# State-space layer: the states and their products with C share one ring of four chunks, and VectorE works on four states at a time in place in two PSUM banks

## The chip, the cores and the metric

The kernel runs on one core of one Trainium2 chip. The metric is the device time of the core in microseconds (us), median of several runs. The engines named here are TensorE (PE in the profile, PEld for its weight loads), VectorE (DVE), ScalarE (ACT), GpSimd (POOL) and SyncE (SP), which issues the DMAs. Each engine runs its own list of instructions in order, and they wait for one another on semaphores.

## The reference, cut to what matters

The program is a vision tower of several layers in one launch. The change touches one of them, a Mamba layer that is computed once forward and once backward over 8 images of 257 tokens (width 256, inner width 512, 32 states). For one image and one direction:

```
uc    = silu(conv4(x @ Win.T)[:512])
x_dbl = uc @ Wx.T                      # rank 16, B (32), C (32)
dt    = softplus(x_dbl[:16] @ Wdt.T + bdt)
A     = -exp(Alog)                     # 512 x 32
step:   h = exp(dt*A) * h + (dt*uc) * B       # h: 512 x 32, over 257 tokens
        y = sum over the 32 states of h * C
out   = ((y + uc*Dp) * silu(z)) @ Wout.T, layer norm, Wfuse
```

The recurrence for `h` is the heavy part: 512 x 32 rows of 256 steps for each of 16 units (8 images, 2 directions). The last token is computed apart.

## The kernel before, in words

The layer is `section_mamba`. The body of a unit u is cut into 16 chunks n. A chunk is one block j of 128 channels and one quarter q of 8 states (q = n // 4, j = n % 4); its working set is 128 partitions x 8 states x 256 steps. Below a chunk lie four "subs" m of two states each, numbered p = 4n + m. For each sub:

- ACT (`decay`, L2326) makes `da = exp(dt*A)`, one instruction per state, one chunk ahead.
- PE (`spread_b`, L2114) spreads the row B of two states over all partitions into one of the four PSUM banks of `pb`, bank p % 4. It may overwrite a bank when the scan four subs earlier is done.
- DVE (`product`, L2494) multiplies that bank in place by `dt*uc`, 128x512. It is issued one sub ahead of the scan that reads it.
- DVE scans the two states (L2513) into `hs`, 128x512, from `da` and the bank.
- In every chunk of q = 1, 2 and 3 the sub m = 3 is "turned": ACT makes the products transposed (`products`, L2348, tile `tp`), PE turns them into the bank (`turn_products`, L2101), and DVE has no product to do.

After two scans, POOL multiplies the half chunk by C (L2013) from `hs` into a second tile `hc`. Both tiles hold two chunks. DVE may start chunk n when POOL is done with chunk n-2 (semaphore `hc_done`), POOL may start chunk n when PE has read chunk n-2 (`y_free`). PE sums the states (`total`, L2127) into `py`, two chunks later than it spreads: in its iteration (n, m) it first spreads sub 4n+m+2 and then sums sub m of chunk n-2. A copy of the last step (`h_l`, L2012) stands between POOL's two halves.

The order is written out by hand in the four `body` functions. Between the chunks of unit u stand the preparations of unit u+1 and the output of unit u-1. Those that matter here:

- PE: `outward` (L2138) in chunk 5, `project` 4 to 7 (L2058) at (6,1), (6,2), (7,0) and (7,1), `b_c_rank` at (8,0), `turn_steps` at (0,1) and (0,3).
- ACT: `take_z` after the decays of n = 6 takes projections 4 to 7 and ends with Silu over `uc` (L2259) and a table load (L2260); the decays of chunk 8 come next, in n = 7.
- POOL: `last_token` after chunk 0, `last_gate` in chunk 2, convolution taps (L1935) after chunks 3 and 4, the softplus parts (L1949 to L1960) after chunks 11, 12 and 13.
- DVE: `out_chunk` (L2466) in chunks 0 and 2, `out_last` (L2471) in chunk 2, `scale` in chunk 11, `add` in chunk 13.

Of the kernel before, what the change touches and what calls it, by code (L numbers as in the profile page):

```python
# [1781 lines left out]
def section_mamba(nc, k, con, dirs, bfuse, normed=0):  # L1782
# [6 lines left out]
    L = T - 1  # L1789
    open_section(nc, k, "mamba")  # L1790
    with ExitStack() as ctx:
# [83 lines left out]
        with nc.Block() as block:  # L1875
# [43 lines left out]
            def _(pool):  # L1919
# [77 lines left out]
                def body(u, v, d, before, after):  # L1997
                    scanned, summed = Turn(u, SUB, 4), Turn(u, NCH, 2)
                    for n in range(NCH):
                        q, j = n // DJ, n % DJ  # L2000
                        if j == 0:
                            pool.wait_ge(s["c_odd" if q % 2 else "c_even"], Turn(u, 32)(16 * (q // 2 + 1)))
                        for half in range(2):
                            part_ = slice(4 * half, 4 * half + 4)
                            pool.wait_ge(s["b_free"], scanned(4 * n + 2 * half + 2))
                            if half == 0:
                                pool.wait_ge(s["y_free"], summed(n - 1))
                            settle(pool, k)
                            if (n, half) == (2, 1) and before is not None:
                                last_gate(u - 1, 1 - v)  # L2010
                            if half:
                                nc.gpsimd.tensor_copy(h_l[:, v, j, q * NQ_:(q + 1) * NQ_], hs[:, n % 2, :, L - 1])  # L2012
                            nc.gpsimd.tensor_tensor(hc[:, n % 2, part_], hs[:, n % 2, part_], cb[:, q % 2, part_, :], ALU.mult).then_inc(s["hc_done"], 1)  # L2013
# [225 lines left out]
            def _(act):  # L2239
# [99 lines left out]
                def products(u, v, q, o, free):  # L2339

                    if o == 0:
# [4 lines left out]
                    st = q * NQ_ + 2 * TM + o  # L2346
                    for h in range(2):
                        ins = nc.scalar.activation(tp[:, TURNED.index(q) % 2, o, h, :], dtut[:, h, :], ACT.Copy, scale=bt[:, v, h, st:st + 1])  # L2348
                    if o:
                        ins.then_inc(s["tp_in"], 1)  # L2350
# [88 lines left out]
            def _(dve):  # L2439
# [55 lines left out]

                def body(u, v, d, before, after):
                    for n in range(NCH):
                        for m in range(4):
                            p = 4 * n + m
                            if p + 1 < SUB:  # L2500
                                if not turned(p + 1):
                                    product(u, v, p + 1)
                            elif after is not None:
                                product(u + 1, 1 - v, 0)
                            if m == 0:
                                dve.wait_ge(s["hc_done"], Turn(u, 2 * NCH, 16)(2 * n - 2))
                            dve.wait_ge(s["da_done"], Turn(u, SUB)(p + 1))
                            if turned(p):
                                dve.wait_ge(s["b_done"], Turn(u, SUB)(p + 1))
                            else:  # L2510
                                dve.wait_ge(s["b_set"], Turn(u, made(SUB - 1))(made(p)))
                            two = lambda ap: ap.rearrange("p s t -> p (s t)")
                            nc.vector.tensor_tensor_scan(two(hs[:, n % 2, 2 * m:2 * m + 2, :]), two(da[:, n % 2, 2 * m:2 * m + 2, :]), two(pb[:, p % 4]), 0.0, ALU.mult, ALU.add).then_inc(s["b_free"], 1)  # L2513
# [1059 lines left out]
```

## Time and profile before

| | |
|---|---|
| median of 3 runs | 3731.81 us (3726.15 to 3732.51) |
| profiled execution | 3738.08 us |
| its span | 3736.3 us |
| the layer in the trace | about 1163 to 2997 us |
| share of the span | PE 85%, DVE 67%, ACT 55%, POOL 51% |
| granted TensorE clock | 0.941 on average |

The span is the time from the first to the last instruction. The shares are averages over layers with different limits; in the 120 us from 2220 to 2340, which lie inside the layer, PE is busy 104.44 us, DVE 112.48, ACT 91.32 and POOL 107.12, at a granted clock of 1.00. In a timeline row the first number is the start, the second the time until the end of the last instruction of the row, and the bracket is the idle time of the engine before it and what ended it. Consecutive instructions of DVE may overlap by their ends, so the distance from start to start can be less than the duration.

### The profile page before, as it was taken

How to read it: one execution, taken by the hardware profiler on the slowest of the kernel's cores; microseconds unless marked ns; L12 is line 12 of the kernel's file. 1: busy time of each engine (PE TensorE's matmuls, PEld its weight loads, DVE VectorE, ACT ScalarE, POOL GpSimd, SP SyncE). 2: the span in 40 equal slices, each digit the busy share in tenths (PEclk: the TensorE clock that was granted, in tenths of full speed). 3: DMA queues.
4: the chain of work that ended last, by engine and by line, in shares of the span. 5: the costliest groups of instructions: out<-in, count | busy, mean ns of one | idle time of the engine just before them, and what ended most of it. 6: DMA issues, size and time to landing. Idle time of an engine off the chain costs nothing. (4 is left out here: it accounts for less than half of the span.)

```text
span 3736.3 us, 61028 instructions
## 1 busy us (share of the span) xinstructions
PE 3177.2 (85%) x19916; PEld 2391.4 (64%) x19916; DVE 2509.6 (67%) x3780; ACT 2060.3 (55%) x4490; POOL 1907.3 (51%) x1672
## 2 busy tenths in 40 slices
PE   0959989989986889888888888898888887999957
PEld 0649976668974566666666666666665665666544
DVE  6351126653126999999999999999999833666541
ACT  0232225551226778777777778777777433666522
POOL 0013312200315898898888898988898600000024
PEclk9779989999997999999999999999999997999965
DMA  3039930012951111111111111111111000000036
GB/s 104 1 122 332 334 112 2 2 42 104 331 200 64 35 36 46 36 35 47 35 49 46 35 37 35 47 35 35 36 46 35 23 12 15 2 2 2 1 96 200
DMA packets 134796, 262.22 MB, mean 70 GB/s; under 512 B 13792, under 2 KB 106328, under 8 KB 123960
## 3 DMA queue, kind: packets, MB, share of 16 engines
q1 hardware_dynamic: 124568, 230.99, 18.8%
q0 software_dynamic: 9888, 27.01, 2.2%
q8 instruction: 175, 2.87, 0.3%
q14 instruction: 165, 1.35, 0.1%
HBM read 233.42 MB, written 24.55 MB: 69 GB/s over the span
## 5 line engine op out<-in xcount | busy, mean ns | idle before, releaser
L2013 POOL TENSOR_TENSOR ssm_hc<-ssm_hs,ssm_cb 128x1024 f32<-128x1024 f32 x512 | 1205.3, 2358 | 178.0 <-PE ssm_py L2127 157.9
L2513 DVE TENSOR_TENSOR_SCAN ssm_hs<-ssm_da,ssm_pb 128x512 f32<-128x512 f32 x1024 | 1222.0, 1208 | 96.0 <-POOL ssm_hc L2013 91.3
L2127 PE MATMUL ssm_py<-ssm_hc,ident 128*128 128x256 f32 x4096 | 1069.2, 384 | 39.2 <-POOL ssm_hc L2013 39.2
L2326 ACT ACTIVATE ssm_da<-ssm_dt,ssm_an 128x255 f32<-128x255 f32 x2048 | 863.8, 498 | 194.1 <-DVE ssm_hs L2513 155.5
L2127 PEld LDWEIGHTS ssm_py<-ssm_hc,ident 128*128 128x128 f32 x4096 | 709.8, 192 | 119.4 <-POOL ssm_hc L2013 47.2
L2494 DVE TENSOR_TENSOR ssm_pb<-ssm_pb,ssm_dtu 128x512 f32<-128x512 f32 x832 | 563.7, 678 | 49.1 <-PE ssm_pb L2114 25.6
L2114 PE MATMUL ssm_pb<-ssm_bst,ssm_eyeb 96*128 96x256 bf16 x1664 | 327.9, 279 | 140.3 <-DVE ssm_hs L2513 121.8
L2114 PEld LDWEIGHTS ssm_pb<-ssm_bst,ssm_eyeb 96*128 96x128 bf16 x1664 | 133.1, 99 | 346.2 <-DVE ssm_hs L2513 248.7
L3353 DVE TENSOR_TENSOR moe_hid<-moe_pu,moe_actg 128x512 f32<-128x512 f32 x71 | 49.1, 692 | 349.1 <-PE moe_pu L2988 349.1
L2988 PEld LDWEIGHTS moe_pu<-moe_xt,moe_up 128*128 128x128 f32 x2272 | 266.8, 193 | 6.4 <-ACT moe_xt L3113 3.0
L2988 PE MATMUL moe_pu<-moe_xt,moe_up 128*128 128x128 f32 x2272 | 267.8, 277 | 1.8 <-ACT moe_xt L3113 1.8
L2858 POOL DMA_INDIRECT moe_xr<-moe_x_dram,moe_rowx x71 | 69.0, 971 | 334.1 <-PE ln_ps L2975 180.0
L1662 DVE TENSOR_REDUCE duo_mxr<-duo_pairs 128x4 f32<-128x1024 f32 x128 | 156.7, 1224 | 101.8 <-PE duo_pairs L1400 76.7
L1570 ACT ACTIVATE duo_ex<-duo_pairs 128x1024 f32<-128x1024 f32 x128 | 131.0, 1023 | 98.0 <-PE duo_pairs L1400 97.9
L2101 PE MATMUL ssm_pb<-ident,ssm_tp 128*128 128x128 f32 x768 | 119.7, 279 | 47.7 <-ACT ssm_tp L2348 34.4
L1396 PE MATMUL duo_pairs<-duo_k,duo_q 32*128 32x256 f32 x1024 | 151.5, 413 | 9.0 <-DVE duo_mxr L1662 3.7
L1400 PE MATMUL duo_pairs<-duo_q,duo_k 32*128 32x256 f32 x1024 | 145.0, 399 | 1.2 <-ACT duo_ex L1570 1.1
L2101 PEld LDWEIGHTS ssm_pb<-ident,ssm_tp 128*128 128x128 f32 x768 | 92.4, 142 | 80.1 <-DVE ssm_hs L2513 52.4
L2058 PE MATMUL ln_ps<-x,ssm_win 128*128 (+1 forms) x512 | 134.7, 387 | 4.0 <-DVE x L351 1.8
L3003 PE MATMUL ln_ps<-moe_down,moe_hid 128*128 128x256 f32 x568 | 134.5, 380 | 1.1 <-ACT moe_yo L3134 1.1
L2864 POOL DMA_INDIRECT moe_y_dram<-moe_yo,moe_rowy x71 | 70.2, 988 | 118.9 <-ACT moe_yo L3134 118.9
L2348 ACT ACTIVATE ssm_tp<-ssm_dtut,ssm_bt 128x512 f32<-128x512 f32 x192 | 125.2, 708 | 0.0
(591 smaller groups left out, 5195.8 us busy)
## 6 DMA issues: line engine op xcount, KB each, us to landing
moe_up<-in_moe_up SPq DMA_DIRECT2D x72, 1024.0 KB, 6.1
ssm_cb<-ssm_c_dram SPq DMA_DIRECT2D x64, 1024.0 KB, 5.6
moe_down<-in_moe_down SPq DMA_DIRECT2D x72, 512.0 KB, 7.1
sw_wt<-in_sw_w SPq DMA_DIRECT2D x64, 192.5 KB
moe_x_dram<-moe_tok SPq DMA_DIRECT2D x32, 128.0 KB
moe_yg<-moe_y_dram SPq DMA_DIRECT2D x16, 256.0 KB, 3.3
tok_w<-in_wd SPq DMA_DIRECT2D x4, 576.0 KB, 12.8
out<-h SPq DMA_DIRECT2D x1, 2056.0 KB, 6.4
```

What stands on the lines that cost most here:

```text
L1396: ins1 = nc.tensor.matmul(dst1[:, o, at], q[r, b1, t * P:t * P + P], kk[r, b1, a, 0:256], start=True, stop=True)
L1400: ins2 = nc.tensor.matmul(dst2[:, o, at], kk[r, b2, a, t * P:t * P + P], q[r, b2, 0:256], start=True, stop=True)
L1662: released(nc.vector.tensor_reduce(mxr[:, u % 2, a, 2 * jp:2 * jp + 2, :], bank("s1", u, a, jp).rearrange("p o (t s) -> p o t s", t=2), AX ...
L2013: nc.gpsimd.tensor_tensor(hc[:, n % 2, part_], hs[:, n % 2, part_], cb[:, q % 2, part_, :], ALU.mult).then_inc(s["hc_done"], 1)
L2058: ins = nc.tensor.matmul(pm[:, n % 2, 0:T], w_in[:, c, n * P:n * P + P], row, start=(c == 0), stop=(c == C - 1))
L2101: ins = nc.tensor.transpose(pb[:, p % 4, o, h * P:h * P + P], tp[:, TURNED.index(q) % 2, o, h, j * P:j * P + P], k.ident[:])
L2114: ins = nc.tensor.matmul(pb[:, p % 4, o, :], one_state(st), bst2[:, v, 0:L], start=True, stop=True)
L2127: ins = nc.tensor.matmul(sums(j), k.ident[:], hc[:, n % 2, st, :], start=False, stop=(q == QN - 1 and st == NQ_ - 1 and j % 2 == 1))
L2326: ins = nc.scalar.activation(da[:, n % 2, 2 * m + o, 1:L], dt2[:, v, j, 1:L], ACT.Exp, scale=a_n[:, d, j, st:st + 1])
L2494: nc.vector.tensor_tensor(b2, b2, dtu2[:, v, j:j + 1, 0:L].broadcast_to([P, 2, L]), ALU.mult).then_inc(s["b_set"], 1)
L2513: nc.vector.tensor_tensor_scan(two(hs[:, n % 2, 2 * m:2 * m + 2, :]), two(da[:, n % 2, 2 * m:2 * m + 2, :]), two(pb[:, p % 4]), 0.0, ALU.m ...
L2988: ins = nc.tensor.matmul(pu[:, b % 2, g, j * P:j * P + P], up[:, b % WR, c, g * HID + j * P:g * HID + j * P + P], xt[:, b % 2, c, :], star ...
```

## The change

1. `hs` becomes a ring of four chunks (`RING = 4`), and `hc` goes. POOL multiplies in place in `hs`. DVE may start chunk n when PE has summed chunk n-4 (`y_free`); POOL no longer waits for PE, and DVE no longer for POOL.
2. POOL waits until both halves of a chunk are scanned (`scanned`), copies the last step first, waits for its own copy (`h_kept`), and then multiplies both halves.
3. The unit of work of DVE is a pair r of subs, four states, 128x1024 over two banks of `pb`. The product of a pair is issued right before its scan, which waits for it. PE's spread of a pair waits for the scan of the pair r-2; `b_done` comes once per pair.
4. The turned work is now the second pair of each chunk of q = 1 and q = 3 (8 of 32 pairs) instead of one sub of each chunk of q = 1, 2 and 3 (12 of 64 subs). ACT's `products` are four instructions at n = 1, 2, 8 and 10 instead of two at n = 1 (twice), 5, 7, 9 and 10.
5. `last_gate` moves from the middle of POOL's chunk 2 to before its chunk 3.

```diff
-        hs = sb("hs", [P, 2, NQ_, L])
-        hc = sb("hc", [P, 2, NQ_, L])
+        hs = sb("hs", [P, RING, NQ_, L])
...
-        TM = 3
-        TURNED = (1, 2, 3)
+        PAIRS = SUB // 2
+        TURNED = (1, 3)
...
-        def turned(p):
-            return p % 4 == TM and p // 4 // DJ in TURNED
+        def turned(r):
+            return r % 2 == 1 and r // 2 // DJ in TURNED
...
+                        pool.wait_ge(s["scanned"], scanned(2 * n + 2))
+                        if n == 3 and before is not None:
+                            last_gate(u - 1, 1 - v)
+                        settle(pool, k)
+                        nc.gpsimd.tensor_copy(h_l[:, v, j, q * NQ_:(q + 1) * NQ_], hs[:, n % RING, :, L - 1]).then_inc(s["h_kept"], 1)
+                        pool.wait_ge(s["h_kept"], Turn(u, NCH)(n + 1))
                         for half in range(2):
...
+                            part_ = hs[:, n % RING, 4 * half:4 * half + 4, :]
+                            nc.gpsimd.tensor_tensor(part_, part_, cb[:, q % 2, 4 * half:4 * half + 4, :], ALU.mult).then_inc(s["hc_done"], 1)
...
+                    r = p // 2
+                    if p % 2 == 0 and (r >= 2 or not (isinstance(u, int) and u == 0)):
+                        pe.wait_ge(s["scanned"], Turn(u, PAIRS)(r - 1))
...
-                    pe.wait_ge(s["b_free"], Turn(u, SUB, 4)(p - 3))
...
-                    ins.then_inc(s["b_done"], 1)
+                    if p % 2:
+                        ins.then_inc(s["b_done"], 1)
...
-                        if n == 1:
-                            for o in range(2):
-                                products(u, v, 1, o, Turn(u, SUB)(0) if before is not None else None)
-                        if n in (5, 7):
-                            products(u, v, 2, n // 2 - 2, Turn(u, SUB)(0) if before is not None else None)
-                        if n in (9, 10):
-                            products(u, v, 3, n - 9, Turn(u, SUB)(32))
+                        if n in (1, 2):
+                            products(u, v, 1, n - 1, Turn(u, PAIRS)(0) if before is not None else None)
+                        if n in (8, 10):
+                            products(u, v, 3, n // 2 - 4, Turn(u, PAIRS)(PAIRS // 2))
...
+                    b4 = pb[:, at:at + 2].rearrange("p g s t -> p (g s) t")
+                    nc.vector.tensor_tensor(b4, b4, dtu2[:, v, j:j + 1, 0:L].broadcast_to([P, 4, L]), ALU.mult).then_inc(s["b_set"], 1)
+
+                def scan(u, r):
+
+                    n, half = r // 2, r % 2
+                    if half == 0 and (n >= RING or not (isinstance(u, int) and u == 0)):
+                        dve.wait_ge(s["y_free"], Turn(u, NCH, 2)(n - RING + 1))
+                    dve.wait_ge(s["da_done"], Turn(u, SUB)(2 * r + 2))
+                    if turned(r):
+                        dve.wait_ge(s["b_done"], Turn(u, PAIRS)(r + 1))
+                    else:
+                        dve.wait_ge(s["b_set"], Turn(u, made(PAIRS - 1))(made(r)))
+                    steps = pb[:, 2 * half:2 * half + 2].rearrange("p g s t -> p (g s t)")
+                    four = lambda ap: ap[:, 4 * half:4 * half + 4, :].rearrange("p s t -> p (s t)")
+                    nc.vector.tensor_tensor_scan(four(hs[:, n % RING]), four(da[:, n % 2]), steps, 0.0, ALU.mult, ALU.add).then_inc(s["scanned"], 1)
```

How the instructions stand on the engines. On DVE, at the start of the first unit, product and scan of a sub before (the product of the next sub stands ahead of a scan):

```order
L2494 TENSOR_TENSOR ssm_pb<-ssm_pb,ssm_dtu 128x512 x2
L2513 SCALAR_TENSOR_TENSOR ssm_hs<-ssm_da,ssm_pb 128x512
L2494 TENSOR_TENSOR ssm_pb<-ssm_pb,ssm_dtu 128x512
L2513 SCALAR_TENSOR_TENSOR ssm_hs<-ssm_da,ssm_pb 128x512
L2494 TENSOR_TENSOR ssm_pb<-ssm_pb,ssm_dtu 128x512
```

and now, at the same place:

```order
L2491 TENSOR_TENSOR ssm_pb<-ssm_pb,ssm_dtu 128x1024
L2505 SCALAR_TENSOR_TENSOR ssm_hs<-ssm_da,ssm_pb 128x1024
L2491 TENSOR_TENSOR ssm_pb<-ssm_pb,ssm_dtu 128x1024
L2505 SCALAR_TENSOR_TENSOR ssm_hs<-ssm_da,ssm_pb 128x1024
L2491 TENSOR_TENSOR ssm_pb<-ssm_pb,ssm_dtu 128x1024
```

Half as many instructions of twice the size, and no second product ahead of the first scan. On PE, the stretch of the first unit from `project` 5 at (6,2) to `project` 7 at (7,1), before:

```order
L2058 MATMUL ln_ps<-x,ssm_win 128x257 x2
L2114 MATMUL ssm_pb<-ssm_bst,ssm_eyeb 128x256 x2
L2127 MATMUL ssm_py<-ssm_hc,ident 128x256 x2
L2114 MATMUL ssm_pb<-ssm_bst,ssm_eyeb 128x256 x2
L2127 MATMUL ssm_py<-ssm_hc,ident 128x256 x2
L2058 MATMUL ln_ps<-x,ssm_win 128x257 x2
L2101 MATMUL ssm_pb<-ident,ssm_tp 128x128 x4
L2127 MATMUL ssm_py<-ssm_hc,ident 128x256 x2
L2058 MATMUL ln_ps<-x,ssm_win 128x257 x2
```

and now:

```order
L2056 MATMUL ln_ps<-x,ssm_win 128x257 x2
L2114 MATMUL ssm_pb<-ssm_bst,ssm_eyeb 128x256 x2
L2128 MATMUL ssm_py<-ssm_hs,ident 128x256 x2
L2098 MATMUL ssm_pb<-ident,ssm_tp 128x128 x4
L2128 MATMUL ssm_py<-ssm_hs,ident 128x256 x2
L2056 MATMUL ln_ps<-x,ssm_win 128x257 x2
L2098 MATMUL ssm_pb<-ident,ssm_tp 128x128 x4
L2128 MATMUL ssm_py<-ssm_hs,ident 128x256 x2
L2056 MATMUL ln_ps<-x,ssm_win 128x257 x2
```

One more group of four transposes stands in place of a spread in each chunk of q = 1; the totals still stand between the spreads. On POOL, three chunks of the first unit before:

```order
L2012 COPY ssm_hl<-ssm_hs 128x8
L2013 TENSOR_TENSOR ssm_hc<-ssm_hs,ssm_cb 128x1024 x2
L2012 COPY ssm_hl<-ssm_hs 128x8
L2013 TENSOR_TENSOR ssm_hc<-ssm_hs,ssm_cb 128x1024 x2
L2012 COPY ssm_hl<-ssm_hs 128x8
```

and now:

```order
L2007 COPY ssm_hl<-ssm_hs 128x8
L2011 TENSOR_TENSOR ssm_hs<-ssm_hs,ssm_cb 128x1024 x2
L2007 COPY ssm_hl<-ssm_hs 128x8
L2011 TENSOR_TENSOR ssm_hs<-ssm_hs,ssm_cb 128x1024 x2
L2007 COPY ssm_hl<-ssm_hs 128x8
```

The rows read alike, but the two products between copies were the second half of one chunk and the first of the next, and are now the two halves of one chunk.

## Rows read from the trace of the kernel before

**Rows 1.** Busy us (instructions) of PE, PEld, DVE, ACT, POOL; PE clock, DMA.
```profile
2220.00:2340.00 120.00, 104.44 (x541) 79.11 (x540) 112.48 (x133) 91.32 (x207) 107.12 (x80) 1.00 0.15 45
```

**Rows 2.** Waits in the layer, DVE then POOL: us, times, longest.
```profile
DVE ssm_hs L2513 <- POOL ssm_hc L2013: 91.3, 46, 2.7
...
POOL ssm_hc L2013 <- PE ssm_py L2127: 157.9, 87, 5.7
```

**Rows 3.** Timeline of DVE, first unit: start us, us, engine, line, operation.
```profile
1180.09 1.21 DVE L2513 TENSOR_TENSOR_SCAN ssm_hs<-ssm_da,ssm_pb 128x512 f32<-128x512 f32 x1
1181.22 0.67 DVE L2494 TENSOR_TENSOR ssm_pb<-ssm_pb,ssm_dtu 128x512 f32<-128x512 f32 x1
1181.80 1.21 DVE L2513 TENSOR_TENSOR_SCAN ssm_hs<-ssm_da,ssm_pb 128x512 f32<-128x512 f32 x1
```

**Rows 4.** Timeline of DVE in the next layer.
```profile
3016.97 0.70 DVE L351 TENSOR_TENSOR x<-x,ln_rstd 128x514 f32<-128x514 f32 x1 [1.51 <-ACT ln_rstd L335]
3017.70 0.69 DVE L2627 TENSOR_REDUCE ada_pool<-x 128x2 f32<-128x514 f32 x1
...
3035.62 1.23 DVE L2634 TENSOR_TENSOR ada_hid<-ada_hid,ada_gcol 128x1028 f32<-128x1028 f32 x1
```

**Rows 5.** Timeline of DVE in one typical unit: chunk 0, an `out_chunk`, 8, next 0.
```profile
2190.16 1.22 DVE L2513 TENSOR_TENSOR_SCAN ssm_hs<-ssm_da,ssm_pb 128x512 f32<-128x512 f32 x1 [2.67 <-POOL ssm_hc L2013]
...
2193.01 0.40 DVE L2466 TENSOR_TENSOR ssm_zs<-ssm_zs,ssm_py 128x256 f32<-128x256 f32 x1
...
2246.02 1.22 DVE L2513 TENSOR_TENSOR_SCAN ssm_hs<-ssm_da,ssm_pb 128x512 f32<-128x512 f32 x1
...
2303.20 1.22 DVE L2513 TENSOR_TENSOR_SCAN ssm_hs<-ssm_da,ssm_pb 128x512 f32<-128x512 f32 x1 [2.49 <-POOL ssm_hc L2013]
```

**Rows 6.** Timeline of POOL, same unit: chunk 14, a gate, 3, 5, 11, 14.
```profile
2185.16 2.34 POOL L2013 TENSOR_TENSOR ssm_hc<-ssm_hs,ssm_cb 128x1024 f32<-128x1024 f32 x1
...
2212.35 0.20 POOL L1995 TENSOR_TENSOR ssm_zs<-ssm_zs,ssm_yl 128x4 f32<-128x4 f32 x1 [0.18 <-POOL ssm_yl L1992]
...
2216.61 2.35 POOL L2013 TENSOR_TENSOR ssm_hc<-ssm_hs,ssm_cb 128x1024 f32<-128x1024 f32 x1 [1.61 <-PE ssm_py L2127]
...
2234.82 2.36 POOL L2013 TENSOR_TENSOR ssm_hc<-ssm_hs,ssm_cb 128x1024 f32<-128x1024 f32 x1 [0.33 <-POOL ssm_e L1935]
2237.12 0.20 POOL L2012 COPY ssm_hl<-ssm_hs 128x8 f32<-128x8 f32 x1
2237.27 4.67 POOL L2013 TENSOR_TENSOR ssm_hc<-ssm_hs,ssm_cb 128x1024 f32<-128x1024 f32 x2
...
2270.93 2.37 POOL L2013 TENSOR_TENSOR ssm_hc<-ssm_hs,ssm_cb 128x1024 f32<-128x1024 f32 x1
...
2298.27 2.34 POOL L2013 TENSOR_TENSOR ssm_hc<-ssm_hs,ssm_cb 128x1024 f32<-128x1024 f32 x1
```

**Rows 7.** Timeline of PE: outward of chunk 5, projections 6 and 7, later.
```profile
2223.11 0.39 PE L2114 MATMUL ssm_pb<-ssm_bst,ssm_eyeb 96*128 96x256 bf16 x2
2223.34 0.67 PE L2124 MATMUL ssm_py<-ssm_uc,ssm_skip 128*128 128x256 f32 x2
2223.85 1.02 PE L2127 MATMUL ssm_py<-ssm_hc,ident 128*128 128x256 f32 x4
2224.71 1.03 PE L2138 MATMUL ln_ps<-ssm_zs,ssm_wout 128*128 128x257 f32 x4
...
2239.05 1.03 PE L2058 MATMUL ln_ps<-x,ssm_win 128*128 x4
2239.91 0.60 PE L2101 MATMUL ssm_pb<-ident,ssm_tp 128*128 128x128 f32 x4
2240.35 1.03 PE L2127 MATMUL ssm_py<-ssm_hc,ident 128*128 128x256 f32 x4
...
2249.57 0.65 PE L2101 MATMUL ssm_pb<-ident,ssm_tp 128*128 128x128 f32 x4 [2.33 <-ACT ssm_tp L2348]
```

**Rows 8.** Timeline of ACT, the decays of chunk 8.
```profile
2244.93 3.29 ACT L2326 ACTIVATE ssm_da<-ssm_dt,ssm_an 128x255 f32<-128x255 f32 x8
```

More of the change, by code:

```diff
@@ L1789, in section_mamba @@
     L = T - 1
+    RING = 4
     open_section(nc, k, "mamba")
@@ L1824, in section_mamba @@
         names = ("w_first w_in w_ready eye_set rates in_back out_back proj_done proj_free lead uc_done xd_done xd_out part_set part_cut stacked last_bc last_out rate_l decay_l sum_l y_last z_last dt_done "
-                 "dt_free dt_exp dt_set crow_in c_out c_even c_odd dtut_done dtut_in tp_in b_done b_free da_done b_set hc_done y_free ys_done o_done o_out "
-                 "sqd var std scaled normed f_done f_out conv_link soft_link soft_low soft_top last_link act_head act_tail").split()
+                 "dt_free dt_exp dt_set crow_in c_out c_even c_odd dtut_done dtut_in tp_in b_done scanned da_done b_set hc_done y_free ys_done o_done o_out "
+                 "sqd var std scaled normed f_done f_out conv_link soft_link soft_low soft_top last_link act_head act_tail h_kept").split()
         s = {n: signal(nc, k.sems, "ssm_" + n) for n in names}
@@ L1830, in section_mamba, with made @@
         SUB = 4 * NCH
-        TM = 3
-        TURNED = (1, 2, 3)
+        PAIRS = SUB // 2
+        TURNED = (1, 3)
         def sums(j):
             return py[:, j // 2, j % 2 * L:j % 2 * L + L]
-        def turned(p):
-            return p % 4 == TM and p // 4 // DJ in TURNED
-        def made(p):
-            return sum(not turned(i) for i in range(p + 1))
+        def turned(r):
+            return r % 2 == 1 and r // 2 // DJ in TURNED
+        def made(r):
+            return sum(not turned(i) for i in range(r + 1))
         def image(u, d):
@@ L1997, in body @@
                 def body(u, v, d, before, after):
-                    scanned, summed = Turn(u, SUB, 4), Turn(u, NCH, 2)
+                    scanned = Turn(u, PAIRS)
                     for n in range(NCH):
@@ L2002, in body @@
                             pool.wait_ge(s["c_odd" if q % 2 else "c_even"], Turn(u, 32)(16 * (q // 2 + 1)))
-                        for half in range(2):
[L2004 to L2013, printed above, removed]
+                        pool.wait_ge(s["scanned"], scanned(2 * n + 2))
[4 more added lines that the diff above has]
+                        pool.wait_ge(s["h_kept"], Turn(u, NCH)(n + 1))
+                        for half in range(2):
+                            part_ = hs[:, n % RING, 4 * half:4 * half + 4, :]
+                            nc.gpsimd.tensor_tensor(part_, part_, cb[:, q % 2, 4 * half:4 * half + 4, :], ALU.mult).then_inc(s["hc_done"], 1)
                         if n == 0 and before is not None:
@@ L2126, in total @@
                         st = 2 * m + o
-                        ins = nc.tensor.matmul(sums(j), k.ident[:], hc[:, n % 2, st, :], start=False, stop=(q == QN - 1 and st == NQ_ - 1 and j % 2 == 1))
+                        ins = nc.tensor.matmul(sums(j), k.ident[:], hs[:, n % RING, st, :], start=False, stop=(q == QN - 1 and st == NQ_ - 1 and j % 2 == 1))
                     if m == 3:
@@ L2322, in decay @@
                     if free is not None:
-                        act.wait_ge(s["b_free"], free)
+                        act.wait_ge(s["scanned"], free)
                     for o in range(2):
@@ L2337, in take_steps, with products @@
                         nc.scalar.copy(dtut[:, h, :], pm[:, h, :]).then_inc(s["dtut_in"], 1)
-                def products(u, v, q, o, free):
-                    if o == 0:
+                def products(u, v, q, i, free):
+                    if i == 0:
                         act.wait_ge(s["last_out"], u + 1)
@@ L2345, in products @@
                             act.wait_ge(s["b_done"], free)
[L2346 to L2350, printed above, removed]
+                    for o in range(2):
+                        st = q * NQ_ + 4 + 2 * i + o
+                        for h in range(2):
+                            ins = nc.scalar.activation(tp[:, i, o, h, :], dtut[:, h, :], ACT.Copy, scale=bt[:, v, h, st:st + 1])
+                    ins.then_inc(s["tp_in"], 1)
                 def decay_last(u):
@@ L2370, in body @@
                         for m in range(4):
-                            free = Turn(u, SUB, 4)(4 * (n - 1) + m + 1) if n or before is not None else None
+                            free = Turn(u, PAIRS)(2 * (n - 1) + m // 2 + 1) if n or before is not None else None
                             if n + 1 < NCH:
@@ L2485, in add, with product @@
                     ins.then_inc(s["f_out"], 1)
-                def product(u, v, p):
-                    j = p // 4 % DJ
-                    if p < 4 * DJ and p % 4 == 0:
+                def product(u, v, r):
+                    j, at = r // 2 % DJ, 2 * (r % 2)
+                    if r < 2 * DJ and r % 2 == 0:
                         dve.wait_ge(s["dt_set"], Turn(u, DJ)(j + 1))
-                    b2 = pb[:, p % 4]
-                    dve.wait_ge(s["b_done"], Turn(u, SUB)(p + 1))
-                    nc.vector.tensor_tensor(b2, b2, dtu2[:, v, j:j + 1, 0:L].broadcast_to([P, 2, L]), ALU.mult).then_inc(s["b_set"], 1)
@@ L2496, in body @@
-                def body(u, v, d, before, after):
[L2497 to L2513, printed above, removed]
+                    dve.wait_ge(s["b_done"], Turn(u, PAIRS)(r + 1))
@@ new lines, in product @@
+                    b4 = pb[:, at:at + 2].rearrange("p g s t -> p (g s) t")
[5 more added lines that the diff above has]
+                    dve.wait_ge(s["da_done"], Turn(u, SUB)(2 * r + 2))
+                    if turned(r):
+                        dve.wait_ge(s["b_done"], Turn(u, PAIRS)(r + 1))
+                    else:
[3 more added lines that the diff above has]
+                    nc.vector.tensor_tensor_scan(four(hs[:, n % RING]), four(da[:, n % 2]), steps, 0.0, ALU.mult, ALU.add).then_inc(s["scanned"], 1)
@@ L2514, in body @@
+                def body(u, v, d, before, after):
+                    for r in range(PAIRS):
+                        n = r // 2
+                        if not turned(r):
+                            product(u, v, r)
+                        scan(u, r)
+                        for m in (2 * (r % 2), 2 * (r % 2) + 1):
                             if before is not None:
```

13 lines of the change are left out of this document (5 added, 8 removed).

## The prediction, on record before the result

> **What bounds the kernel now.** I read the windows first. In 120 us of the layer DVE is busy 112.48, POOL 107.12, PE 104.44 and ACT 91.32 [rows 1]: no engine is free enough to say that only DVE counts. Then the waits: DVE waits for POOL 46 times, 91.3 us in the whole layer, while POOL waits for PE 157.9 us [rows 2]. Two engines that wait for each other's buffers in turn are bound by a cycle, and the timelines give it. One unit lasts 2303.20 - 2190.16 = 113.04 us [rows 5], and DVE begins it when POOL ends chunk 14 of the unit before: POOL starts chunk 14 at 2185.16, a chunk takes 4.77 (2.30 from product to copy, 0.15 from copy to product [rows 6], 2.32), and DVE's scan starts at 2190.16 after a wait of 2.67. On POOL's marks the unit has three arcs [rows 6]: chunk 14 to chunk 3, 31.45 us (2185.16 to 2216.61), in which POOL waits for DVE and PE; chunk 3 to chunk 11, 54.32 (to 2270.93), in which PE, then ACT, then DVE set the pace; chunk 11 to the next chunk 14, 27.34 (to 2298.27), POOL alone without a gap. Their sum is 113.11. Everything below is a difference on these arcs. It is made against the profiled execution, 3738.08 us, which is 6.27 above the median of the runs, 3731.81; the difference is then laid on the median.
>
> **Prices on DVE.** Before, a product is followed after 0.58 us and a scan after 1.13 [rows 3]; a pair of subs costs 3.42. The duration of a product of twice the size: 1.23 at 1028 elements, with 0.68 at 512 a fixed part of 0.13 [rows 3, 4]. So the product of four states takes 1.23, and the scan 2 x 1.21 - 0.13 = 2.29, of which the next instruction hides 0.08 (1.21 against 1.13 [rows 3]). But a scan that waits for the product in front of it loses that overlap and pays a gap: 3016.97 + 0.70 to 3017.70 is 0.03 [rows 4]. The new pair is 1.23 + 0.03 + 2.21 = 3.47, and with the tail of a PSUM product as before (0.67 + 0.53) 3.44. I take 3.44: half the instructions save two fixed parts, and the waiting scan gives them back. Bounds of a pair: 3.32, if the wait costs nothing (0.03 + 0.08 off), and 3.59, if the gap is the 0.18 that POOL pays behind its own instruction [rows 6]. A turned pair costs 2.21. Per chunk: q = 0 was 6.84 and is 6.88; q = 1 and 3 were 3 x 0.58 + 4 x 1.13 = 6.26 and are 5.65; q = 2 was 6.26 and is 6.88. The unit's sum falls by about 2.3 us, but where the scans are awaited matters.
>
> The Trainium skill, page "VectorE: DVE Perf Modes", section "The DRAIN you can't avoid", speaks against the loss: it says that chained VectorE instructions cost the same with a semaphore after each as with one at the end. The rows differ by 0.11 us between an instruction that waits for the one before and one that does not; I go by the rows, and the page's rule is the second rival.
>
> **What the ring frees.** Less than four chunks. PE's order is kept: sub 4n+2 is spread, then POOL's first half of chunk n-2 is summed, then sub 4n+3 is spread. So DVE's second pair of chunk n waits for POOL's first half of chunk n-2, and the first pair of chunk n+1 for its second half; behind that waiting matmul stand, on PE, all later spreads and projections, and DVE and ACT wait for those. The ring's own wait (`y_free`, chunk n-4) comes after these and is never last. Before, chunk n could not be scanned until POOL had finished n-2; now it is about half to one chunk looser.
>
> **Arc chunk 14 to 3.** POOL's first half of 14 ends 0.27 + 2.36 = 2.63 after its start (the copy is first now). PE starts 0.05 later, sums for 0.87, and spreads, 0.39 to its end, 0.03 more to DVE [rows 7, 4]: 3.97. Then seven pairs of DVE (the second of chunk 0, then chunks 1 to 3), 7 x 3.44 = 24.1; three `out_chunk` of 0.40 less 0.08 overlap [rows 5] and `out_last`, which I take at 0.2, 1.1 together; the scan's tail and POOL's start 0.3: 29.5. Before 31.45: -1.95. Here the change pays.
>
> **Arc chunk 3 to 11.** DVE ends chunk 3 0.2 before POOL takes it, and PE can begin iteration 4: four totals of 0.87, the skip 0.51, two turned spreads of 0.44, two plain of 0.23, a projection of 0.86, so 6.2 us; to the first `outward` of chunk 5 it is 0.44 + 0.51 + 0.87 more [rows 7]. From there to projection 6 it was 2239.05 - 2224.71 = 14.34 with PE never idle [rows 7]; two of the spreads on the way become transposes, +0.21 each, so 14.8. Projection 6 starts at 7.8 + 14.8 = 22.6 after POOL's chunk 3 (before 22.44). POOL's route to it is no shorter: chunk 5 starts at 18.21 + 0.23, its first half ends 2.63 later, and PE sums it: 22.0. Then Silu and table load, 5.88 to the decays of chunk 8 [rows 7, 8], and a pair needs four decays, 1.70 of the 3.29 of eight [rows 8], where a sub needed two: DVE's first scan of chunk 8 at 30.3, before 29.41 (2246.02 [rows 5]). Then one scan, 2.2, and seven pairs, 24.1, since all of q = 2 is now multiplied on DVE; POOL takes only whole chunks, +0.3: 56.9. Before 54.32, with half a chunk: +2.6. The wait of PE for ACT's turned products (2.33 [rows 7]) is gone with q = 2, but it lay beside POOL's chunk 7 and cost DVE 1.3 of slack.
>
> **Arc chunk 11 to 14.** POOL's chunk: copy 0.20 with a gap of 0.08, then 2 x 2.30 = 4.88 against 4.77, three times: +0.3. Bounds of the gap: 0 to 0.18 [rows 6], so 0 to +0.6. ACT's extra work at n = 8 and 10 (four turned products in a row for two, +1.3 each) lies beside DVE's 27 us of q = 2.
>
> **Sum.** -1.95 + 2.6 + 0.3 = +1.0 us a unit, for the 14 units between first and last +14. The first unit pays 0.8 for two more decays; in the last one DVE wins 2.4 and POOL's whole last chunk costs 2.4. In all +15: 3753 for the profiled execution, 3747 for the median. Since the sum follows only the waits that are certain, and further waits could only add, but DVE's pair (14 on the path) ranges from -1.7 to +2.1 a unit, the forecast's own range is 3722 to 3777.
>
> **Rivals.**
> 1. *More waits from pairs.* PE may refill two banks only when a whole pair is scanned, and its long iterations (chunk 5: 8.7 us against 5.65 of DVE) come in one block; ACT's four turned products at once delay decays. One more wait of the size of PE's for ACT, 2.33 [rows 7], per unit: +3.3 x 14 = +47, 3779. For it: ACT was busy 91 of 120 [rows 1]. Against it: q = 2 no longer needs ACT.
> 2. *The wait for the own product costs nothing.* A pair is 3.32: 14 x 0.12 = 1.7 off, -0.7 a unit, -9: 3723. For it: half as many instructions; against: rows 4.
> 3. *Faster, the other side: the ring decouples.* If PE's totals are never what DVE's pair waits for at the unit's start, POOL's own list is the bound: its 107.12 busy in 120 [rows 1] is 101 a unit, with 1.8 for sixteen copies and 3 for the gaps of its own chains 105.7, plus the 2.6 of arc two: 108.3, -4.7 x 14 = -66: 3666. It decides as soon as DVE can be a full chunk further ahead at chunk 14. Against it stands PE's order of spread and total.
>
> **Chances.** Forecast 0.50, rival 1 0.22, rival 2 0.20, rival 3 0.08. A change within 0.2% (7.5 us) is what a measurement of this kernel can't tell from none. Faster: rival 3, just over half of rival 2 (0.11), 0.06 of the forecast: 0.25. Same: 0.09 of rival 2 and 0.13 of the forecast: 0.22. Slower: the rest, 0.53. The range that leaves out rival 3 and the end of rival 1 is 3708 to 3780; the likeliest is 3747.
>
> **What would show it.** The unit at about 114 us, from one `out_last` to the next. DVE's scans at 2.28 us, its products at 1.2, and 0.03 between product and scan; if they touch or overlap, rival 2. DVE's waits at POOL gone, and in their place waits at PE in the second pair of chunk 0 (about 2.9 us, behind POOL's chunk 14) and at ACT's decay in chunk 8 (3 us). POOL idle 4 us before chunk 11, nearly nowhere else. PE's waits at ACT's turned tile gone. I am wrong if DVE's second pair of chunk 0 starts without a wait, if POOL's 1024-element product in place is not 2.36, or if the unit is under 112.

## The result and the profile after

The changed kernel takes 3761.26 us (median of 4 runs, 3755.07 to 3769.97) against 3732.16 for the kernel before beside it: a ratio of 1.0087, 95% interval 1.0063 to 1.0111. It is slower, by 29 us; I had forecast 15. The profiled execution took 3769.97 us. Two executions of `e_first` below (3908.07 and 5340.53 us) were in a slower state than all others of that kernel, and neither its median nor its ratio counts them.

From one `out_last` to the next, the unit lasts 116.04 us on average over 14 units, against 113.45 before. 14 x 2.59 is 36 us. The rest of the two profiled executions does not help to place single microseconds: before, the program ran 757.0 us from the last `out_last` to its end, and after, with the same code there, 735.6. In the twelve other profiles this stretch takes 736 to 742 us, so the 757.0 is a chance of that one execution and no effect of the change. So I compare units, and totals by their ratio.

The windows, of the stretch of [rows 1] (columns as there):

```profile
2220.00:2340.00 120.00, 99.91 (x517) 76.58 (x515) 106.61 (x67) 88.67 (x201) 105.54 (x79) 0.99 0.11 36
```

DVE is busy 106.61 of 120 us, before 112.48, and PE is less busy too. So the loss is not more work, it is waiting. The waits in the layer: what waits, for whom, us in total, times, longest:

```profile
DVE ssm_pb L2491 <- PE ssm_pb L2114: 135.1, 89, 3.9
...
PE ssm_py L2128 <- POOL ssm_hs L2011: 75.8, 32, 4.1
...
DVE ssm_hs L2505 <- ACT ssm_da L2327: 28.8, 15, 1.9
```

DVE's 91.3 us of waits at POOL [rows 2] are gone, and 135.1 us of waits for PE's spreads stand there (23.1 before). The link to POOL now goes through PE, which waits for POOL 75.8 us (39.2 before). One unit on DVE (its first arc, 31.33 us, is shorter than in most units, 31.9). The wait that matters most is that of 3.76 us, ahead of the second pair of chunk 0:

```profile
2221.12 2.29 DVE L2505 TENSOR_TENSOR_SCAN ssm_hs<-ssm_da,ssm_pb 128x1024 f32<-128x1024 f32 x1
2223.32 0.40 DVE L2463 TENSOR_TENSOR ssm_zs<-ssm_zs,ssm_py 128x256 f32<-128x256 f32 x1
2227.48 1.23 DVE L2491 TENSOR_TENSOR ssm_pb<-ssm_pb,ssm_dtu 128x1024 f32<-128x1024 f32 x1 [3.76 <-PE ssm_pb L2114]
...
2235.97 2.29 DVE L2505 TENSOR_TENSOR_SCAN ssm_hs<-ssm_da,ssm_pb 128x1024 f32<-128x1024 f32 x1
2238.17 1.21 DVE L2491 TENSOR_TENSOR ssm_pb<-ssm_pb,ssm_dtu 128x1024 f32<-128x1024 f32 x1
2239.41 2.29 DVE L2505 TENSOR_TENSOR_SCAN ssm_hs<-ssm_da,ssm_pb 128x1024 f32<-128x1024 f32 x1
```

2239.41 - 2235.97 is the pair's price, 3.44. 2238.17 + 1.21 to 2239.41 is the gap, 0.03. PE at the same time:

```profile
2220.44 0.39 PE L2114 MATMUL ssm_pb<-ssm_bst,ssm_eyeb 96*128 96x256 bf16 x2
2224.94 2.07 PE L2128 MATMUL ssm_py<-ssm_hs,ident 128*128 128x256 f32 x4 [4.12 <-POOL ssm_hs L2011]
2226.81 0.63 PE L2114 MATMUL ssm_pb<-ssm_bst,ssm_eyeb 96*128 96x256 bf16 x2
2227.24 1.44 PE L2128 MATMUL ssm_py<-ssm_hs,ident 128*128 128x256 f32 x4
...
2229.18 1.03 PE L2128 MATMUL ssm_py<-ssm_hs,ident 128*128 128x256 f32 x4
```

and the window there (the granted clock is the 0.56):

```profile
2224.90:2228.50 3.60, 3.56 (x10) 2.67 (x11) 1.02 (x1) 0.00 (x0) 3.52 (x3) 0.56 0.00 0
```

PE waited 4.12 us for POOL's first half of chunk 14. After that its four matmuls took 2.07 us where they take 1.03 a little later. The granted clock was 0.50 (1.2 GHz) from 2224.90 to 2226.80, 0.63 from there to 2228.50, and 1.00 (2.4 GHz) from 2228.50 to 2232.00. The spread that DVE waits for came about 1.2 us late. On POOL, chunks 3, 10 and 11:

```profile
2253.61 0.19 POOL L2007 COPY ssm_hl<-ssm_hs 128x8 f32<-128x8 f32 x1
...
2303.03 0.19 POOL L2007 COPY ssm_hl<-ssm_hs 128x8 f32<-128x8 f32 x1 [1.36 <-DVE ssm_hs L2505]
2303.31 4.67 POOL L2011 TENSOR_TENSOR ssm_hs<-ssm_hs,ssm_cb 128x1024 f32<-128x1024 f32 x2
2307.94 0.40 POOL L1974 TENSOR_TENSOR ssm_dal<-ssm_an,ssm_dt 128x128 f32<-128x128 f32 x1
2309.93 0.19 POOL L2007 COPY ssm_hl<-ssm_hs 128x8 f32<-128x8 f32 x1 [1.59 <-DVE ssm_hs L2505]
2310.20 4.68 POOL L2011 TENSOR_TENSOR ssm_hs<-ssm_hs,ssm_cb 128x1024 f32<-128x1024 f32 x2
```

In the arcs of the prediction (means over 14 units, from POOL's copy to POOL's copy):

| arc on POOL, us | before | forecast | after |
|---|---|---|---|
| chunk 14 to 3 | 31.4 | 29.5 | 31.72 |
| 3 to 11 | 54.6 | 56.9 | 56.48 |
| 11 to 14 | 27.4 | 27.64 | 27.70 |

The error is in the first arc, which was to become 1.95 us shorter and did not. (The prediction's own numbers for before, 31.45, 54.32 and 27.34, are of one typical unit; the means of before add up to 113.45.)

### The profile page after: what moved, and what is told of

Its sections match the earlier page's. It is cut to its first block and busy times, and to the rows that moved or that the text cites. A ratio compares the mean times of both kernels' runs of the same rounds, so it can differ in the third digit from the quotient of the medians.

```text
span 3768.1 us, 58111 instructions
## 1 busy us (share of the span) xinstructions
PE 3204.6 (85%) x20044; PEld 2434.3 (65%) x20044; DVE 2467.5 (65%) x2820; ACT 2082.9 (55%) x4554; POOL 1913.9 (51%) x1672
## 5 line engine op out<-in xcount | busy, mean ns | idle before, releaser
L2505 DVE TENSOR_TENSOR_SCAN ssm_hs<-ssm_da,ssm_pb 128x1024 f32<-128x1024 f32 x512 | 1162.9, 2284 | 71.5 <-ACT ssm_da L2327 34.0
L2011 POOL TENSOR_TENSOR ssm_hs<-ssm_hs,ssm_cb 128x1024 f32<-128x1024 f32 x512 | 1195.3, 2355 | 21.0 <-POOL ssm_hl L2007 0.6
L2128 PE MATMUL ssm_py<-ssm_hs,ident 128*128 128x256 f32 x4096 | 1091.5, 390 | 76.7 <-POOL ssm_hs L2011 76.7
L2128 PEld LDWEIGHTS ssm_py<-ssm_hs,ident 128*128 128x128 f32 x4096 | 723.6, 196 | 162.1 <-POOL ssm_hs L2011 85.9
L2491 DVE TENSOR_TENSOR ssm_pb<-ssm_pb,ssm_dtu 128x1024 f32<-128x1024 f32 x384 | 466.8, 1216 | 159.2 <-PE ssm_pb L2114 135.4
L2114 PE MATMUL ssm_pb<-ssm_bst,ssm_eyeb 96*128 96x256 bf16 x1536 | 306.5, 282 | 135.3 <-DVE ssm_hs L2505 119.7
L2098 PE MATMUL ssm_pb<-ident,ssm_tp 128*128 128x128 f32 x1024 | 158.9, 278 | 34.0 <-DVE ssm_hs L2505 34.0
L2098 PEld LDWEIGHTS ssm_pb<-ident,ssm_tp 128*128 128x128 f32 x1024 | 122.3, 142 | 76.0 <-DVE ssm_hs L2505 42.8
L2350 ACT ACTIVATE ssm_tp<-ssm_dtut,ssm_bt 128x512 f32<-128x512 f32 x256 | 162.9, 708 | 0.0
L2007 POOL COPY ssm_hl<-ssm_hs 128x8 f32<-128x8 f32 x256 | 49.2, 192 | 173.6 <-DVE ssm_hs L2505 152.0
```

The source lines that it names most:

```text
L2011: nc.gpsimd.tensor_tensor(part_, part_, cb[:, q % 2, 4 * half:4 * half + 4, :], ALU.mult).then_inc(s["hc_done"], 1)
L2128: ins = nc.tensor.matmul(sums(j), k.ident[:], hs[:, n % RING, st, :], start=False, stop=(q == QN - 1 and st == NQ_ - 1 and j % 2 == 1))
L2350: ins = nc.scalar.activation(tp[:, i, o, h, :], dtut[:, h, :], ACT.Copy, scale=bt[:, v, h, st:st + 1])
L2491: nc.vector.tensor_tensor(b4, b4, dtu2[:, v, j:j + 1, 0:L].broadcast_to([P, 4, L]), ALU.mult).then_inc(s["b_set"], 1)
L2505: nc.vector.tensor_tensor_scan(four(hs[:, n % RING]), four(da[:, n % 2]), steps, 0.0, ALU.mult, ALU.add).then_inc(s["scanned"], 1)
```

## The experiments

Twelve more kernels ran. Each ratio is to the kernel before on the same chip, over the runs of both, and need not be the quotient of two medians; "unit" is the mean from `out_last` to `out_last` in the one profiled execution.

| run | median us | ratio, 95% interval | unit us |
|---|---|---|---|
| the change | 3761.26 | 1.0087 (1.0063 to 1.0111) | 116.04 |
| e_ring: ring alone | 3755.49 | 1.0087 (1.0058 to 1.0116) | 116.18 |
| e_pairs: pairs alone | 3772.08 | 1.0155 (1.0119 to 1.0192) | 117.25 |
| e_warm | 3733.72 | 1.0059 (1.0031 to 1.0088) | 114.62 |
| e_gate | 3755.28 | 1.0104 (1.0068 to 1.0139) | 116.03 |
| e_first | 3726.87 | 1.0029 (1.0004 to 1.0055) | 113.60 |
| e_lag | 3729.41 | 1.0033 (1.0008 to 1.0059) | 114.13 |
| e_ringlag | 3701.21 | 0.9965 (0.9942 to 0.9989) | 112.70 |
| e_lag_y | 3686.45 | 0.9924 (0.9895 to 0.9953) | 111.31 |
| e_ringlag_y | 3651.89 | 0.9839 (0.9806 to 0.9871) | 109.54 |
| e_half | 3712.84 | 0.9985 (0.9958 to 1.0011) | 112.80 |
| e_best | 3656.66 | 0.9850 (0.9816 to 0.9885) | 109.34 |
| e_half11 | 3734.67 | 1.0049 (1.0025 to 1.0073) | 114.24 |

**e_ring, e_pairs: each part alone.** `e_ring` is the kernel before with points 1, 2 and 5 of the change; `e_pairs` is the change with `hs` and `hc` of two chunks and POOL's loop of before.

> The ring alone: hs of four chunks, POOL in place and in whole chunks, the gate before chunk 3, while DVE, PE and ACT keep subs of two states, the product one sub ahead and the 12 turned subs. My theory, by which the loss comes from the pairs: DVE's sub 3 of chunk 0, not its whole second pair, waits for PE behind POOL's chunk 14, which is 1.7 us of slack; q = 2 keeps its turned subs (1.2 us a unit in the arc from chunk 3 to 11). A unit of about 111 to 112 us against 113.4 before and 115.9 after: 3700 to 3715 us, faster than before. Rival, by which POOL's whole chunks and its copy in front cost the time: 115 us a unit, 3750 us or more.

> The pairs alone: DVE, PE and ACT as after (four states an instruction, product right before its scan, 8 turned pairs), while POOL works by halves from hs of two chunks into hc of two chunks with the waits of before, gate in chunk 2. My theory: arc 14 to 3 as before plus 0.3 us, arc 3 to 11 2 to 3 us longer, so 115.5 to 117 us a unit: 3765 to 3790. Rival, by which pairs cost nothing by themselves: 113.4 us a unit, 3732.

Pairs alone: 117.25, just above the 115.5 to 117 that I expected, plus 3.8 us a unit. The ring alone: my theory fell. It costs 2.7 us a unit all by itself, and with both the loss is 2.6, not the sum. POOL's marks of `e_ring` say where: chunk 14 to 3 31.45, as before, and 3 to 11 57.0 against 54.6. PE in `e_ring`, chunk 7:

```profile
2267.33 1.13 PE L2125 MATMUL ssm_py<-ssm_hs,ident 128*128 128x256 f32 x4 [1.84 <-POOL ssm_hs L2011]
2268.30 1.54 PE L2056 MATMUL ln_ps<-x,ssm_win 128*128 x4
2269.63 1.06 PE L2099 MATMUL ssm_pb<-ident,ssm_tp 128*128 128x128 f32 x4
2270.49 1.83 PE L2125 MATMUL ssm_py<-ssm_hs,ident 128*128 128x256 f32 x4
```

PE waits 1.84 us for POOL's chunk 5, which it did not do before, then works through the projections slowly (0.60 us before for the transposes [rows 7], 1.06 here; granted clock 0.84 from 2266 to 2270 and 0.74 from 2270 to 2274), and DVE then waits 4.36 us for a spread. My reading is that POOL takes a chunk only when all of it is scanned, so its chunks 3 to 5, with the taps behind 3 and 4, come later against DVE: the ring and the whole chunks came in one part, and the second took what the first gave. That split is argued and not shown, since the ring with POOL by halves and totals two chunks behind was not run.

**e_warm: the clock.** In the PE program, ahead of the total of sub (0, 0), from the second unit on:

```
+ if (n, m) == (0, 0):
+     for o in range(WARM):         # WARM = 32
+         nc.tensor.matmul(pb[:, 2, o % 2, :], one_state(4 + o % 2), bst2[:, v, 0:L], start=True, stop=True)
```

> The changed kernel with 32 more matmuls on PE in each unit from the second on, where it waits 4.1 us for POOL's chunk 14 before its first total: they write the bank of sub 2 again with the same values. Theory: after that wait PE runs at a granted clock of 0.56 for 3.6 us, and DVE's second pair of chunk 0 comes 1.2 us late; with PE busy the clock stays at 1.00, and the unit falls from 115.9 to 114.7 us: 3743. Rival A, the late pair is caught up by slack later: no change, 3761. Rival B, the extra matmuls push the total back: slower than 3765.

114.62: 1.4 us less a unit. The times point the same way, more weakly: `e_gate`, whose unit is that of the change, took 3755.28 beside it on the same chip, 21.6 us more than `e_warm` by the medians and 17 by the ratios, whose intervals overlap. PE in `e_warm`:

```profile
2299.48 3.66 PE L2169 MATMUL ssm_pb<-ssm_bst,ssm_eyeb 96*128 96x256 bf16 x32
2303.78 1.13 PE L2129 MATMUL ssm_py<-ssm_hs,ident 128*128 128x256 f32 x4 [0.64 <-POOL ssm_hs L2012]
2304.74 0.38 PE L2115 MATMUL ssm_pb<-ssm_bst,ssm_eyeb 96*128 96x256 bf16 x2
2304.97 1.03 PE L2129 MATMUL ssm_py<-ssm_hs,ident 128*128 128x256 f32 x4
```

The same total takes 1.13 instead of 2.07, and DVE waits 2.70 instead of 3.76 for the spread behind it. This is half of the loss, got back with matmuls that only write the same values again. They don't help in every unit: from POOL's chunk 14 to DVE's second pair it is 5.2 us in 13 of 15 units of the change, and 4.1 in 10 of 15 units here, but 4.7 to 5.2 in the other five.

**e_gate: the gate out of the path.** `last_gate` ahead of `pool.wait_ge(s["scanned"], ...)` in chunk 3.

> The changed kernel with POOL's last_gate (two small instructions, 0.52 us) issued ahead of its wait for the scans of chunk 3 instead of behind it. Theory: the 0.52 us lies on the path of POOL's chunk 3; 0.5 us less a unit, 115.4: 3753. Rival: PE or DVE set the pace there, no change: 3761.

The rival holds. POOL's arc 14 to 3 is 0.55 shorter (30.78, 2198.55 to 2229.33, against 31.33, 2222.28 to 2253.61, in the same unit of the change), the next arc 0.55 longer. POOL's chunk 3 had slack; a mark on one engine is no proof that it is on the path.

**e_first, e_lag, e_ringlag: how deep the ring is.** `e_first` issues the spreads of subs p and p+1 together ahead of their two totals. `e_lag` (gate as in `e_gate`) and `e_ringlag` (from `e_ring`) have

```
- if n >= 2:
-     total(u, v, d, n - 2, m)
+ if n >= LAG:                      # LAG = 3
+     total(u, v, d, n - LAG, m)
...
- if n in (0, 2) and m in (1, 2):
-     out_chunk(u - 1, 1 - v, before, n + m - 1)
+ if n in (1, 3) and m in (1, 2):
+     out_chunk(u - 1, 1 - v, before, n + m - 2)
```

> The changed kernel with PE's order changed: both spreads of a pair stand together ahead of the two totals, so DVE's second pair of chunk 0 no longer waits for POOL's first half of chunk 14; the first pair of chunk 1 does. Theory, by which PE's order of spread and total is what makes the ring worth less than a chunk: one pair (3.4 us) of slack, arc 14 to 3 shorter by 3 to 3.4 us, the other arcs as they are; unit 112.5 to 113 us, ratio to before 0.995 to 1.000. Rival, by which POOL's own list or PE's long iterations take it back: unit 115 us or more, ratio 1.006 or more.

> The changed kernel with PE's totals three chunks behind its spreads instead of two (DVE's output chunks then stand in its chunks 1 and 3, and the gate ahead of POOL's wait in chunk 3): the ring's full depth is in use. Theory: DVE gets a whole chunk (6.9 us) more slack against POOL; POOL's own list, 105.7 us with its gaps, and the arc from 3 to 11 become the bound: unit 108 to 111 us, ratio 0.97 to 0.99. Rival, by which depth is worth nothing because DVE's pairs and the projections set the pace: 115 us, ratio 1.007.

> The ring alone (DVE, PE and ACT by subs of two, 12 turned subs) with the same totals three chunks behind. Theory: as the pairs with three chunks, and 1 to 2 us a unit less, since q = 2 keeps its turned subs: unit 107 to 110 us, ratio 0.96 to 0.98. Rival, by which it is the pairs that make use of the depth: 113 us or more, ratio 1.00 or more.

`e_first` gives 2.4 us a unit where I expected 3 to 3.4: PE's order of spread and total held the ring back. Its gain can't be added to that of `e_warm`. PE still waits 4.20 us there, and the eight matmuls behind take 3.60 us where they take 1.89 later, but DVE's second pair no longer stands behind them; how much the order gives without the clock is not shown. The deeper lag fell short of what I expected in both kernels (114.13 for 108 to 111, 112.70 for 107 to 110). DVE in `e_lag` and then in `e_ringlag`:

```profile
2213.82 0.28 DVE L2469 TENSOR_REDUCE ssm_yl<-ssm_tl 128x4 f32<-128x128 f32 x1 [1.71 <-POOL ssm_tl L1987]
```

```profile
2210.46 0.28 DVE L2470 TENSOR_REDUCE ssm_yl<-ssm_tl 128x4 f32<-128x128 f32 x1 [3.18 <-POOL ssm_tl L1987]
```

DVE now runs so far ahead that it comes to `out_last` before POOL has ended `last_token`, and stands there, with scans behind it that POOL then waits for.

**e_lag_y, e_ringlag_y: that wait taken away.** `out_last` at `(n, m) == (2, 2)` instead of `(2, 0)`.

> The changed kernel with totals three chunks behind and DVE's out_last one pair later (behind the second pair of chunk 2). Theory: with the deep ring DVE reaches out_last before POOL's last_token is done and waits 1.71 us there, in front of the scans that POOL then lacks (1.30 us idle before its chunk 3); moved, that idle goes and POOL's own list is the bound from chunk 11 to 3: unit 112.8 us against 114.1, ratio 0.998. Rival: the wait is only replaced by another, no change, 1.003.

> The ring alone (subs of two) with totals three chunks behind, and DVE's out_last two subs later, behind (2, 2). Theory: DVE waits 3.18 us for POOL's last_token there and POOL then 0.64 and 1.99 us for scans; moved, both idle times go: unit 110.1 us against 112.7, ratio 0.986. Rival, by which POOL's chunks 2 and 3 only wait for something else: ratio 0.996.

A line that moves one reduction of 0.28 us is worth 2.8 and 3.2 us a unit, more than the idle time of POOL that I counted (1.30, and 0.64 + 1.99). In `e_lag` PE's longest wait of a typical unit was 3.11 us, and the 10 us from 2210 to 2220 that hold it had a granted clock of 0.85; that wait goes too, but I did not measure its share apart. The pairs with their other turned chunks cost 1.8 us a unit here (111.31 against 109.54), with the same ring and lag.

**e_half, e_half11, e_best: POOL by halves where it waits for DVE.**

```
+ SPLIT = (3, 8, 9, 10, 11)         # e_half11: (11,)
...
+ for half in range(2):
+     if n in SPLIT:                # each half waits for its own scans
+         pool.wait_ge(s["scanned"], scanned(2 * n + half + 1))
+     if n in SPLIT or half == 0:   # then its own copy, 4 or 8 states
```

> The changed kernel with POOL working by halves (a copy of four last steps ahead of each half, a second copy for it) in chunks 3, 8, 9, 10 and 11 alone, where POOL waits for DVE; totals two chunks behind as in the change. Theory, by which POOL's whole chunks cost half a chunk where POOL waits for DVE: POOL ends chunk 11 2.36 us earlier less 0.27 for the copy, and everything to the next chunk 3 follows: unit 113.9 us against 116.0, ratio 0.999 to 1.001. Rival, by which PE and DVE set the pace there (my prediction put only 0.3 us on it): unit 115.7 us, ratio 1.006.

> The changed kernel with POOL working by halves in chunk 11 alone (two copies of four last steps, one product after each pair of DVE). Theory: it is the end of POOL's chunk 11, from which POOL alone sets the time up to chunk 14, that whole chunks push back: a whole chunk begins 0.3 us behind DVE's second pair and takes 4.87, a half 2.6. Chunk 11 alone gives 2.3 to 2.6 of the 3.2 us a unit that halves in chunks 3, 8, 9, 10 and 11 gave: unit 113.4 to 113.8 us, ratio 1.001 to 1.004. Rival, by which chunk 3 gave most of it: unit 115.5 us or more, ratio 1.007.

> The ring with subs of two, totals three chunks behind, out_last behind (2, 2), and POOL by halves in chunks 3, 8, 9, 10 and 11: all that the runs point to. Theory: 110.1 us of the former less 2.1 for the halves, 108.0 us a unit, ratio 0.978. Rival, by which the halves bring nothing: 110.1 us, ratio 0.986.

`e_half` gives 3.2 us a unit in the change, more than the 2.1 that I expected and more than its loss (the total is not told from before). Chunk 11 alone gives 1.8, less than I expected. Chunk 11 of `e_half`:

```profile
2251.23 0.41 POOL L1975 TENSOR_TENSOR ssm_dal<-ssm_an,ssm_dt 128x128 f32<-128x128 f32 x1
2252.10 0.19 POOL L2016 COPY ssm_hl<-ssm_hs 128x4 f32<-128x4 f32 x1 [0.46 <-DVE ssm_hs L2513]
2252.37 2.35 POOL L2019 TENSOR_TENSOR ssm_hs<-ssm_hs,ssm_cb 128x1024 f32<-128x1024 f32 x1
2255.55 0.19 POOL L2016 COPY ssm_hl<-ssm_hs 128x4 f32<-128x4 f32 x1 [0.83 <-DVE ssm_hs L2513]
2255.81 2.37 POOL L2019 TENSOR_TENSOR ssm_hs<-ssm_hs,ssm_cb 128x1024 f32<-128x1024 f32 x1
```

POOL ends the chunk 2.6 us after it gets DVE's last scan (2255.55 to 2258.18), in the change 5.0 (2309.93 to 2314.88). With chunk 11 alone split, its first half can't start when it is scanned: POOL is still at the whole chunk 10 and begins at 2296.68 without a wait. Marks on DVE, from the end of its last scan of one chunk to that of the other (means over 14 units), show where the halves pay:

| arc on DVE, us | chunk 3 to 7 | 7 to 11 | 11 to 3 |
|---|---|---|---|
| before | 26.9 | 27.2 | 59.4 |
| the change | 26.5 | 30.5 | 58.9 |
| e_half | 26.5 | 30.4 | 56.0 |
| e_half11 | 26.5 | 30.5 | 57.0 |
| e_ringlag_y | 26.2 | 28.5 | 54.9 |
| e_best | 26.2 | 28.3 | 54.9 |

All that `e_half` gains lies behind chunk 11, and splitting chunk 3 gave at most 0.1. In `e_best` the halves bring next to nothing (109.34 against 109.54, ratios the same within their intervals): POOL ends chunk 11 2.8 us after DVE there and 5.2 in `e_ringlag_y`, and the arc behind it is 54.9 in both. DVE is busy 1355.5 and 1353.0 us of the 1400 from 1400 to 2800, or 97%, so little waiting is left for any handover to save. Both kernels beat the kernel before by 1.5 to 1.6%, the best of this study.

## Why the prediction was right, and where it was not

The direction, the range and the prices held; the size was half, because the saving of the first arc did not come. The forecast unit was about 114, the measured one 116.04: +2.2 in the first arc, -0.4 in the second, +0.1 in the third.

- *Prices on DVE.* Scan 2.28 and product 1.22 on average, gap 0.03, pair 3.44: as worked out. With it rival 2 falls. The Trainium skill, page "VectorE: DVE Perf Modes", section "The DRAIN you can't avoid", says of eight chained copies that the semaphore after each costs nothing extra. This trace does not agree: the waiting scan starts 0.03 after the product ends, a product behind a scan 0.09 before it ends.
- *What the ring frees.* Right: PE's order ties DVE to POOL, as `e_first` and the kernels with the deeper lag show. DVE's wait in chunk 0 was forecast at 2.9 and came at 3.76.
- *Arc 14 to 3, the step that failed.* The saving of 1.95 did not come. Its term of 3.97, from POOL's chunk 14 to DVE's second pair, took PE's durations from [rows 7], where PE had been busy. Behind an idle of 4.12 us it ran slower, and the term is 5.20 (2222.28 to 2227.48); `e_warm` gives 1.4 us a unit for it. Another 0.5 is `last_gate`, which the sum of this arc left out and which is given back in the next (`e_gate`). The two explain nearly all of the 31.33 of the unit shown. The mean of 31.72 has 0.4 more, and this is the clock again: in 10 of 15 units PE is slow until past the spread of the next pair, so that DVE waits a second time, 0.3 to 0.7 us (first row below, an earlier unit), which it does in no unit of `e_warm`. The trace of before had warned of the slow clock in this very arc (second row: a total behind PE's waits of 1.91, 1.23 and 0.45 us, at a granted clock of 0.53 from 2193.30 to 2196.90). With `e_warm`'s 1.4, the forecast of +1.0 would have been +2.4, near the measured +2.6, but partly by luck: +1.0 was reckoned from one unit of 113.1, not from the mean of 113.45.

```profile
1416.84 1.23 DVE L2491 TENSOR_TENSOR ssm_pb<-ssm_pb,ssm_dtu 128x1024 f32<-128x1024 f32 x1 [0.31 <-PE ssm_pb L2114]
...
2193.38 1.87 PE L2127 MATMUL ssm_py<-ssm_hc,ident 128*128 128x256 f32 x4
```

- *Arc 3 to 11.* 56.9 forecast, 56.48 measured, +1.9 against the mean of before. DVE's first scan of chunk 8 stands 29.7 after POOL's chunk 3 (forecast 30.3), with 0.76 and 1.93 of waits. DVE's own marks put the growth at chunks 8 to 11 (30.5 against 27.2), where all products are now its own, as the sum had it. But POOL's idle time was forecast as 4 us before chunk 11 and "nearly nowhere else"; it was 2.67, 1.33, 1.36 and 1.59 before chunks 8 to 11, and 1.61 and 2.31 before chunk 2 and the gate. What the whole chunks cost had no term of its own: POOL hands chunk 11 over 5.1 us after DVE's last scan instead of 3.4, and halves gave back 3.2 us a unit (`e_half`).
- *Arc 11 to 14.* A chunk of 4.88 was forecast, 4.86 measured (2222.28 to 2227.14). PE's waits for ACT's turned tile are gone, as said.
- *Rival 1*, one more wait of 2.3 us a unit: PE's long iterations do make DVE wait for spreads in chunks 5 to 7 (1.63, 1.62 and 0.76 us), but the arc that holds them came out 0.4 below the forecast. *Rival 3* named its condition rightly, DVE a full chunk further ahead at chunk 14. It needs another order on PE, and with it, and `out_last` moved, the unit is 111.3 with pairs, not 108.3: in a typical unit of `e_lag_y` POOL still waits 2.64, 1.33, 1.36 and 1.58 us for DVE before chunks 8 to 11, 6.9 us where I had allowed 2.6.

Open: why `out_last` gave more than POOL's idle time, and what the ring gives alone without whole chunks.

## What to carry to other kernels

A deeper ring is worth only as much as the order of the engine that releases and refills it lets through: look for the in-order instruction that waits for the slow side and has the fast side's work behind it, and move that first (the order on PE, then one reduction on DVE, gave 6.6 us a unit in the ring of subs). A coarser step saves little where the fixed part is 0.1 us, and hands over later to every engine behind it. When a step ends a long wait of PE, read the granted clock and the durations right behind that wait in the trace, and not from a stretch where PE was busy: here four matmuls took 2.07 us behind 4.12 us of idle, and 1.13 behind 1.28. And place a loss by the marks of more than one engine.

## What the runs showed of the hardware

- After 4.12 us without a matmul PE's next totals took 2.07 instead of 1.03 us; after 1.84 us (`e_ring`) the first total took 1.13, but four transposes 2.3 us later 1.06 instead of 0.60; after 0.64 us behind 32 filling matmuls, 1.13 and then 1.03.
- A filling bf16 matmul of 256 columns into a bank that is not yet released took 0.114 us (3.66 for 32), and the unit was 1.4 us shorter with them.
- GpSimd's product of 128x1024 takes 2.36 us in place as into another tile.
